# Graph layers on one core: the source-row scatters of attention spread over eight steps, a ring of eight output buffers, the bias added three slots a step

### Which function is being tuned?

```python
h = relu(layernorm(x))                      # x now holds the first layer's result
q = (h @ Wq.T + bq).reshape(M, H, Dh)
kv = (h @ Wkv.T + bkv).reshape(M, H, 2 * Dh)
k, v = kv[..., :Dh], kv[..., Dh:]
a = einsum('ehc,ehc->eh', q[tgt], k[src]) * scale
ex = exp(a - segment_max(a, tgt)[tgt])
attn = ex / segment_sum(ex, tgt)[tgt]
o = segment_sum(attn[..., None] * v[src], tgt).reshape(M, C)
x = x + o @ Wo.T + bo
```

### What was edited?

The source-row scatters are spread over steps 1 to 8 (2, 3, 2, 3, 2, 3, 2, 3 slots); VectorE adds bo to three slots at the end of each of its steps 0 to 5 and to two in step 6, and nothing ahead of step 0. A scatter waits for the additions that its slots need. The destination scatters begin in step 9, two a step until they have caught up, and the projected rows wait in a ring of eight buffers (space of the query and key weights, no longer read then) instead of two. The last destination scatter is in the same step as before.

```diff
--- before.py
+++ after.py
@@ -30,6 +30,10 @@
 FLAT = N * D // P
 NCH = -(-FLAT // CH)
 FIRST = 12
+SRC_STEPS = 8
+BIAS_SLOTS = 3
+SENT_AT_ONCE = 2
+YR = 8
 REST = NCH - FIRST - NT
 EPS = 1e-5
 Y0 = 1.0 / math.sqrt(4.0 * math.pi)
@@ -59,9 +63,22 @@
     return not isinstance(t, int) or 0 <= t < NT
 
 
-def sent_with(step):
-
-    return NT * (step - 1) // (PEEL - 1), NT * step // (PEEL - 1)
+def src_rows_of(step):
+
+    return NT * (step - 1) // SRC_STEPS, NT * step // SRC_STEPS
+
+
+def biased_by(step):
+
+    return min(BIAS_SLOTS * (step + 1), NT)
+
+
+def dst_rows_of(step):
+
+    if step <= SRC_STEPS:
+        return range(0)
+    sent = [min((SENT_AT_ONCE * k), NT, SRC_STEPS + k - 3) for k in (step - SRC_STEPS - 1, step - SRC_STEPS)]
+    return range(max(sent[0], 0), max(sent[1], 0))
 
 
 def chunk_width(c):
@@ -208,7 +225,7 @@
         rden = pair("rden", [P, H])
         o_sb = [hs_o[:, 2 + b, :] for b in range(2)]
         oT = [base[b][:, 0:D] for b in range(2)]
-        y = Pt
+        y = [WA[:, r // 4, r % 4, :] for r in range(YR)]
 
         banks = [pb(f"bank{i}", [P, 512]) for i in range(8)]
         den_bank = banks[6][:, 0:H]
@@ -543,18 +560,18 @@
                     for q in range(2):
                         eng.wait_ge(base_out[q], 8 * NCH)
                         eng.memset(va[q][:, D:D + H], 1.0).then_inc(g_ones, 1)
-                if real(tau - 4):
-                    t = tau - 4
+                if 1 <= tau <= SRC_STEPS:
+                    t0, t1 = src_rows_of(tau)
+                    eng.wait_ge(bv_xo, -(-t1 // BIAS_SLOTS))
+                    for t in range(t0, t1):
+                        scatter(out, srow_i[:, t:t + 1], XO[:, t, :], N, cg_src)
+                for t in dst_rows_of(tau):
+                    if t == 0:
+                        eng.wait_ge(cg_src, 16 * NT)
                     wait(eng, cv_y, t + 1)
-                    scatter(out, pick("oc", t, b, drow_i, [c_out]), y[b][:, :], N, c_out[b])
-                if isinstance(tau, int) and 1 <= tau < PEEL:
-
-                    eng.wait_ge(bv_xo, min(tau, 2))
-                    for t in range(*sent_with(tau)):
-                        scatter(out, srow_i[:, t:t + 1], XO[:, t, :], N, cg_src)
-                    if tau == PEEL - 1:
-                        eng.wait_ge(cg_src, 16 * NT)
-            over_tiles(eng, 4, step_c)
+                    wait(eng, c_out[t % 2], dma_count(t - 2, t % 2))
+                    scatter(out, drow_i[:, t:t + 1], y[t % YR], N, c_out[t % 2])
+            over_tiles(eng, 5, step_c)
             for b in range(2):
                 eng.wait_ge(c_out[b], 8 * NT)
 
@@ -1168,11 +1185,8 @@
                    .then_inc(bv_xo, 1)
             for b in range(2):
                 eng.wait_ge(b_x1c[b], 8 * NT)
-            base_rows(0, sent_with(1)[1])
 
             def step_c(tau, b):
-                if isinstance(tau, int) and tau == 1:
-                    base_rows(sent_with(2)[0], NT)
                 if real(tau - 2):
                     t = tau - 2
                     wait(eng, cs_aT, t + 1)
@@ -1196,9 +1210,9 @@
                 if real(tau - 3):
                     t, q = tau - 3, 1 - b
                     wait(eng, cp_y, t + 1)
-                    wait(eng, c_out[q], dma_count(t - 2, q))
+                    wait(eng, c_out[(t - YR) % 2], dma_count(t - YR, (t - YR) % 2))
                     wait(eng, cg_y, t + 1)
-                    eng.tensor_tensor(y[q][:, :], banks[7][:, :], xb[q][:, :], ALU.add).then_inc(cv_y, 1)
+                    eng.tensor_tensor(y[t % YR], banks[7][:, :], xb[q][:, :], ALU.add).then_inc(cv_y, 1)
                 if real(tau):
                     wait(eng, c_xd[b], dma_count(tau, b))
                     eng.bn_stats(st[b][:, 0:6], xd[b][:, :])
@@ -1266,6 +1280,8 @@
                     wait(eng, cs_hTs, tau + 1)
                     eng.scalar_tensor_tensor(hTs[b][:, 1], banks[0][:, :], H_SCALE, hTs[b][:, 0],
                                              ALU.mult, ALU.subtract).then_inc(cv_hTs, 1)
+                if BIAS_SLOTS * tau < NT:
+                    base_rows(BIAS_SLOTS * tau, biased_by(tau))
             over_tiles(eng, 3, step_c, PEEL_A)
```

### What did one profiled run look like?

The page is one execution under the profiler, slowest core; times in us unless marked ns, Lnnn a source line. Parts: engine busy times, 40 slices in busy tenths (PEclk is TensorE's granted clock), DMA queues, the critical chain, the costliest instruction groups (busy, mean ns, idle before and its releaser), DMA issues.

```text
span 724.5 us, 7722 instructions
## 1 busy us (share of the span) xinstructions
PE 502.0 (69%) x2180; PEld 280.1 (39%) x2180; DVE 459.1 (63%) x1151; ACT 294.4 (41%) x468; POOL 340.1 (47%) x306
## 2 busy tenths in 40 slices
PE   5779245646555713346615478999999999999972
PEld 2746133434344501223302233445544554455431
DVE  8657656555565566457755455777777777777650
ACT  0735223323232543449941232545444444445310
POOL 1544637644232363444238776455545554554210
PEclk9989678877786855559855789999999999999995
DMA  6565688879786456897742232112121221121000
GB/s 178 193 227 177 202 252 252 221 183 183 203 223 174 128 142 240 221 308 238 226 158 93 97 126 80 57 45 62 62 62 46 60 71 50 55 66 58 13 25 9
DMA packets 47434, 98.99 MB, mean 137 GB/s; under 512 B 20463, under 2 KB 21379, under 8 KB 46606
## 3 DMA queue, kind: packets, MB, share of 16 engines
q1 hardware_dynamic: 31394, 62.05, 28.4%
q0 software_dynamic: 16000, 36.47, 18.2%
HBM read 62.50 MB, written 41.54 MB: 144 GB/s over the span
## 4 chain that ended last, share of the span: by engine, by line
PE 37%; DMA 37%; POOL 7%; issue 6%; DVE 5%; SPq 4%; ACT 2%; POOLq 0%; DVEq 0%; ACTq 0%
DMA out_dram<-base 25%; PE bank L843 19%; PE bank L900 10%; DMA base<-x_dram 7%; POOL out_dram L454 3%; POOL base L308 2%; PE bank L868 2%; DMA Pt<-psort_scratch 2%; DMA xg<-x_dram,sx_i 2%; ACT base L665 2%; PE bank L884 1%; SPq L363 1%; PE bank L875 1%; SPq L357 1%; PE bank L824 1%
## 5 line engine op out<-in xcount | busy, mean ns | idle before, releaser
L843 PE MATMUL bank<-WT,hT 128*128 128x512 f16 x480 | 114.7, 390 | 0.0
L900 PE MATMUL bank<-WA,base 128*128 128x512 f32 x160 | 76.4, 621 | 3.8 <-ACT base L665 1.3
L308 DVE TENSOR_TENSOR base<-base,bo_rot 128x1024 f32<-128x1024 f32 (+1 forms) x28 | 33.3, 1190 | 67.5 <-DMA base<-x_dram 67.5
L824 PE MATMUL bank<-Pt,mask 128*128 128x512 f32 x40 | 31.6, 884 | 54.0 <-DVE Pt L1123 43.3
L843 PEld LDWEIGHTS bank<-WT,hT 128*128 128x128 f16 x480 | 46.7, 101 | 51.7 <-issue 6.3
L537 POOL TENSOR_TENSOR WT<-WT,bo_sb 128x512 f32<-128x512 f32 x20 | 25.2, 1262 | 83.7 <-DVE Pt L1201 83.6
L843 PE MATMUL bank<-WT,M 128*128 128x512 f16 x240 | 57.6, 391 | 0.0
L454 POOL DMA_INDIRECT psort_scratch<-Pt,rank_s x20 | 20.5, 1024 | 74.0 <-DVE Pt L1032 73.4
L797 PE MATMUL bank<-ident,hd 128*128 128x128 f32 x20 | 7.8, 389 | 63.8 <-DVE hd L1024 63.8
L449 POOL DMA_INDIRECT xg<-x_dram,sx_i x20 | 23.7, 1184 | 51.4 <-DVE XO L1134 45.4
L900 PEld LDWEIGHTS bank<-WA,base 128*128 128x128 f32 x160 | 29.7, 196 | 39.8 <-issue 30.1
(11 more groups left out here) (244 smaller groups left out, 1397.9 us busy)
## 6 DMA issues: line engine op xcount, KB each, us to landing
base<-x_dram SPq DMA_DIRECT2D x39, 512.0 KB, 5.1
out_dram<-base SPq DMA_DIRECT2D x39, 512.0 KB, 5.7
Pt<-psort_scratch SPq DMA_DIRECT2D x20, 256.0 KB, 4.0
x1c_scratch<-XO SPq DMA_DIRECT2D x20, 256.0 KB, 2.5
XO<-drec_scratch SPq DMA_DIRECT2D x1, 2542.0 KB, 13.9
XO<-skey_scratch SPq DMA_DIRECT2D x1, 1271.0 KB, 10.6
WA<-wq_dram SPq DMA_DIRECT2D x1, 1024.0 KB, 10.2
WA<-wk_dram SPq DMA_DIRECT2D x1, 1024.0 KB, 6.9
```

The source lines that it names most:

```text
L308: eng.tensor_tensor(v, v, bo_rot[:, 0:w].unsqueeze(1).broadcast_to([P, k, w]), ALU.add)\
L824: eng.matmul(banks[q][:, :], mask[q][:, :], Pt[q][:, :], start=True, stop=True).then_inc(bp_cum, 1)
L843: last = eng.matmul(bank[:, :], h_parts[:, a, k * C:(k + 1) * C], w_parts[:, w, c, k, :], start=(k == 0 and i == 0), stop=(k == 3 and i == 2))
L900: last = eng.matmul(banks[7][:, :], oT[b][:, k * C:(k + 1) * C], wo_sb[:, k, :], start=(k == 0), stop=(k == 3))
```

### How fast was the old version?

| | us |
|---|---|
| median of three runs | 728.64 |
| the profiled execution's own time | 726.54 |
| its span | 724.5 |
| TensorE, VectorE, GpSimd, ScalarE busy | 502.0, 459.1, 340.1, 294.4 |
| second gather of `updated` issued, tiles 0 to 5, at | 379.36, 402.73, 420.22, 440.68, 450.87, 466.94 |
| second statistics (L1206) begin, tiles 0 to 5, at | 384.89, 406.23, 423.70, 444.14, 457.99, 472.32 |
| last split (L1267) begins, tiles 0 to 4, at | 392.00, 415.37, 433.74, 453.51, 467.84 |
| 454.3 to 468.6: TensorE busy, VectorE busy, GpSimd busy | 14.16, 10.75, 7.32 |

### What was predicted before the run?

Later steps were taken as bound by TensorE at 14.33 us each, so only attention's pipeline fill would change. Gains of 2.0, 4.4 and 0.6 us against losses of 2.7 and 6.6 gave +2.3 us: 731 us, range 726 to 736.5.

### Did it help?

The kernel now needs 0.87% more time.

The changed kernel takes 734.5 us (median of seven runs, 728.56 to 737.85) against 728.64 us of the kernel before (seven runs, 724.92 to 733.32): ratio 1.0087, 95% interval 1.0049 to 1.0124, so 0.9% slower, about 6.3 us of 728.64. The profiled execution took 737.85 us, the longest of the seven; its span is 735.8 us. Every ratio in this document leaves out the executions that took over 1.5% longer than the fastest of their kernel, so it can differ from the quotient of the two medians by up to 0.3%.

What follows compares the result with a forecast made beforehand.

Steps and rivals of the forecast that it cites:

- The place of the loss: Step 4 loses 6.6 us, since its gathers, issued before at 449.54 ahead of step 3's split, now follow it.
- the chain's turn: Steps 1 to 4: VectorE's step, 1.65 us addition, two or three scatters and 4.8 us make 19 to 20.5 us.
- VectorE's step: Within one turn of steps 1 to 4: from the second row's statistics to the last split, about 10 us.
- the three slots: Within one turn: VectorE's bias addition to three slots costs about 1.65 us.
- the three scatters: Within one turn: GpSimd's three source-row scatters take 3.9 us (two take 2.6).
- the gathers: Within one turn: 4.8 us from the first gather's issue to the second statistics.
- Steps 5 to 8: GpSimd's slack just about covers the two or three scatters; VectorE's 3.5 us idle a step is enough for 1.65.
- strongest way to a slower end: Steps 5 to 8 each wait another 1.5 us for late gathers, giving 737 us.
- the 2.0 us of the prediction: Step 0: second statistics start 2.0 us earlier, as the gather is no longer held up by the six-slot addition.
- within 0.5%: Whole kernel: time within 0.5% of the kernel before, chance 0.54.
- The ring of eight buffers and the paired destination scatters: Destination side: they move nothing, as the last scatter stays in its step.

### Why was the prediction nearly right, and which step was mis-sized?

**The main cause** of the slower time (734.5 us, ratio 1.0087) is a closed chain that the change builds in attention's first steps: VectorE adds the bias to three slots at the end of a step, GpSimd's source scatters of the next step wait for that, and the gathers that VectorE needs to go on stand behind those scatters in GpSimd's queue. The scatters wait 36.0 us for the addition, in four places. With each addition made one group of three slots earlier, and the same twenty scatters and seven additions of nearly the same cost, that wait is gone and the kernel runs at 0.966 of the time before instead of 1.009. With the wait taken away from step 4 alone it runs at 0.995.

**The place of the loss was forecast.** The prediction said that the changed kernel would be ahead until the last turn of the chain and lose there, since the kernel before issued tile 4's gathers while VectorE was still busy with tile 3. Measured from attention's first gather to the second statistics of a tile, it was ahead by 5.6 us at tile 1 and 2.1 us at tile 3, and 5.5 us behind at tile 4.

**The mis-sized term is the chain's turn.** By the prediction's sum the changed kernel would be 2.3 us behind at tile 4, and its forecast was 731 us; it was 5.5 us behind there. The sum joined VectorE's step, the addition, the scatters and the gathers end to end, with nothing between the end of the addition and the first scatter. The trace has 0.82 or 0.83 us there in each of the four turns (an addition ends at 459.75, the scatter starts at 460.57), 3.3 us in all. The other terms were each a little off, and cancel over the four turns: the three slots took 1.75 us for 1.65, the three scatters up to 4.06 for 3.9, the gathers 4.8 to 5.0 for 4.8, together about 1.1 us more; VectorE's own steps were about 1.3 us shorter in all than the sum has them. The price of the hand-over could be read before the change, where the last destination scatter waits for VectorE (7.94 and 10.80 us of idle time ahead of the two instructions):

```profile
711.60 0.69 DVE L1201 TENSOR_TENSOR Pt<-bank,WT 128x512 f32<-128x512 f32 x1 [7.94 <-PE bank L900]
713.09 0.97 POOL L454 DMA_INDIRECT out_dram<-Pt,drow_i  x1 [10.80 <-DVE Pt L1201]
```

The addition ends at 712.29 and the scatter starts 0.80 us later.

**Left out: the clock.** After TensorE had been idle for 5.27 us behind the late gather, twelve matmuls took 4.48 us that had taken 2.76 before, and the stretch from tile 4's statistics to its last split took 10.90 us, 1.05 more than before the change (91.03 - 81.18 = 9.85, at a granted clock of 1.00). With the wait taken away from step 4 the granted clock was 1.00 there too, and the stretch took 8.96. The Trainium skill, on the page "TensorE: Matmul & The Clock Gate", section "HAM oscillation — how this bites in real kernels", ties such a fall to TensorE idling while it waits for a DMA; the trace agrees, with 1.00 in 458.0 to 469.5 us and 0.71 in the 11.6 us behind, though here TensorE waited for VectorE and only VectorE for the DMA. This price, too, stood in the trace before the change, one tile earlier, where twelve such matmuls took 4.42 us behind a wait and 2.75 us a step later:

```profile
445.87 1.12 PE L868 MATMUL bank<-vw_f,mask 128*128 128x512 f32 x2 [3.46 <-DVE vw_f L1220]
...
447.50 4.42 PE L843 MATMUL bank<-WT,hT 128*128 128x512 f16 x12
...
463.49 2.75 PE L843 MATMUL bank<-WT,hT 128*128 128x512 f16 x12
```

**Steps 5 to 8 were said to move nothing**, and cost about 0.9 us once: an addition of VectorE at 495.37 (1.75 us) ran beside the gather that tile 6 needs, which stood behind three scatters, and that gather's issue took 2.30 instead of 1.05 us; tile 6's statistics waited 1.47 us. The prediction's strongest way to a slower end was such a wait of 1.5 us in each of these steps; it came in one of them. The same hold-up gave the first gain: without the six-slot addition ahead of step 0, tile 0's second statistics began 6.13 instead of 8.08 us after the first gather, as the 2.0 us of the prediction, and with that addition put back it was 8.10 again. The Trainium skill, on the page "SBUF — State Buffer", section "SBUF: two separate sides", describes an exclusive lock on a port pair that VectorE and GpSimd share; while VectorE holds it in a 2-port mode, GpSimd can't write the descriptors of its DMAs. The trace agrees in the timing, as the gather's issue ends at 498.04, 0.92 us after the addition's end at 497.12; that it is this lock, no run here shows.

**The balance.** 5.5 us at tile 4, 1.05 in the stretch of the low clock and 0.9 of step 6, less 0.2 given back in the next step, are the 7.2 us by which attention is longer in the trace. The 2.0 us by which the part behind the last scatter is shorter (9.4 instead of 11.4) would make 5.2 of it, if they are the change's; the medians differ by 5.9 us, and the ratio says 6.3 us with 3.6 to 9.0. The forecast held "within 0.5%" for the likeliest outcome, and that did not come: the cause and the direction were there, at 2.3 us instead of about 6. The ring of eight buffers and the paired destination scatters were said to move nothing. They move nothing that can be seen in the steps, which last 14.3 us as before from step 7 on; whether the shorter end is theirs is open.

### What carries over to other kernels?

When work is cut into pieces and handed from one engine's step end to another engine's queue, follow the queue beyond it: if what the first engine needs next stands behind the piece that waits for it, the two engines take turns instead of overlapping. One group of lead, made ahead of the loop (or the scatters sent one step later), opened the chain here, at the same number of instructions: it was the difference between 0.9% slower and 3.4% faster (over 4% with the scatters one step later). In summing such a chain, put a price on each hand-over (0.8 us here from VectorE to a GpSimd scatter) and on the clock behind each new idle stretch of TensorE, and read both from a place in the trace where one engine really waits for the other.

### What did the runs show of the hardware?

- From the end of an addition on VectorE to the start of the GpSimd scatter that waits for it: 0.82, 0.82, 0.83 and 0.83 us in four cases of the changed kernel, 0.80 at the last scatter of the kernel before. Scatters that wait for nothing start 0.30 us after the one before.
- A GpSimd gather or scatter whose issue began while VectorE ran one of the bias additions (f32, two operands) ended 0.84 to 0.92 us after the addition, in all 18 cases of the six traces and with additions of 1.22 to 7.80 us: a scatter at 393.10 + 7.97 = 401.07 against 392.61 + 7.62 = 400.23 and a gather at 382.44 against 381.57 in the kernel before, a gather at 498.04 against 497.12 in the changed kernel. Most such issues take about 1.0 us. An issue that had begun before the addition was not held to its end.
- One late gather cost more than its wait: with the wait taken away from step 4, the turn was 6.8 us shorter and the stretch behind it another 1.9 us, with a granted clock of 1.00 where it had been 0.71.
